# Two residual blocks of attention and experts: the order of work in slots 0 to 2

### What does this kernel compute?

```python
x = x + tanh(g_xattn[0]) * L0_xattn(layernorm(x), ctx, mask)     # product of two matrices rounded to fp8
x = x + tanh(g_ffn[0])   * L0_ffn(layernorm(x), ...)             # 2 of 8 experts for a sequence, then @ w3
x = x + tanh(g_xattn[1]) * L1_xattn(layernorm(x), ctx, ctx)      # causal attention, 16 heads of 16
x = x + tanh(g_ffn[1])   * L1_ffn(layernorm(x), Wr, br, W1, W2)  # 4 of 16 blocks for a token, gelu

# L1_xattn, per head:
scores = q @ k.T * SCALE;  scores = where(causal, -inf, scores)
out = exp(scores - rowmax) / sum(exp(scores - rowmax)) @ v
# L1_ffn:
h = gelu(x @ W1.T, exact) * mask_of_chosen_blocks;  y = h @ W2.T
```

### What was edited?

In slot 0 batch 0's maxima are transposed and copied there, at steps 14 and 12 of the two engines' lists, without the wait for batch 1's copies, into another bank; before, this was at step 2 of slot 1. In slot 1 the heads start at step 3 instead of 7. Behind step 22 of slot 1 two heads of batch 1 (scores, exponential, mask) come in front of the last values of batch 0, and slot 2 starts with the third head. The transposes, copies and split of batch 3's queries, the cast of W2 and its difference (in four parts) move into slot 2. The ones in `vaug` are set by VectorE instead of GpSimd, and two waits at the head of slot 2 move to where they are used. Idle turns are matmuls whose result nobody reads: fewer of them stand ahead of slot 0, and some are added in slot 0 and at the end of slot 1.

```diff
 LAG = 7
+FIRST_LAG = 3
+AHEAD = 2
...
         def max_bank(b):
-            return (5, 6, 5, 0)[b]
+            return (4, 6, 5, 0)[b]
...
-        TRANSPOSES2, COPIES2 = (4, 5, 10, 12), (5, 6, 11, 13)
+        TRANSPOSES2, COPIES2 = (4, 5, 9, 11), (5, 6, 10, 12)
+        TRANSPOSES3, COPIES3 = (6, 8, 10, 12), (7, 9, 11, 13)
...
+        def transposed_later(s):
...
+            return 2 if s == 1 else 3
...
-            return i - LAG if s == 1 else i
+            return i - FIRST_LAG if s == 1 else i + AHEAD if s == 2 else i
...
                 nc.gpsimd.tensor_tensor(first_parts(t)[:, :, 5, :], first_rest(t), first_parts(t)[:, :, 3, :], ALU.subtract).then_inc(qpart_done, 1)
+            inverse_std(2, 2)
+            inverse_std(2, 3)
             W1_rest(1)
-            inverse_std(2, 2)
             query_rest(1)
-            inverse_std(2, 3)
             query_low(1)
-            pool.wait_ge(xatt_ps, B)
-            nc.gpsimd.memset(vaug[:, :, :, HD:2 * HD].rearrange("p t h d -> p (t h) d"), 1.0).then_inc(vones_done, 1)
...
-            pool.wait_ge(in_W2, 16)
-            pool.wait_ge(W2_high, 1)
-            nc.gpsimd.tensor_tensor(W2_l[:].rearrange("p m n -> p (m n)"), raw_w,
-                                    W2_h[:].rearrange("p m n -> p (m n)").bitcast(F32), ALU.subtract).then_inc(W2_low, 1)
+            def causal(u):
+                pool.wait_ge(exp_done, u + 1)
+                diagonal = prob[:, u % NPROB, :].rearrange("p (a q) -> p a q", q=P)[:, 0:3:2, :]
+                where(diagonal, [[0, TB], [1, P]], 0, -1, ALU.is_ge, 0.0).then_inc(prob_done, 1)
...
+            def W2_rest(n):
+                m = slice(2 * n, 2 * (n + 1))
+                pool.wait_ge(in_W2, 16)
+                pool.wait_ge(W2_high, 1)
+                nc.gpsimd.tensor_tensor(W2_l[:, m, :].rearrange("p m n -> p (m n)"), raw_w[:, 2 * D * n:2 * D * (n + 1)],
+                                        W2_h[:, m, :].rearrange("p m n -> p (m n)").bitcast(F32), ALU.subtract).then_inc(W2_low, 1)
...
                 for i in range(STEPS):
-                    if s == 1 and i == 10:
-                        query_rest(3)
+                    if s == 2 and i in (8, 11, 14, 17):
+                        W2_rest((i - 8) // 3)
+                    if s == 2 and i == 4:
+                        query_low(3)
                     if 1 <= s <= B and 0 <= output_step(s, i) < H:
-                        u = H * (s - 1) + output_step(s, i)
...
-                        pool.wait_ge(exp_done, u + 1)
-                        diagonal = prob[:, u % NPROB, :].rearrange("p (a q) -> p a q", q=P)[:, 0:3:2, :]
-                        where(diagonal, [[0, TB], [1, P]], 0, -1, ALU.is_ge, 0.0).then_inc(prob_done, 1)
+                        causal(H * (s - 1) + output_step(s, i))
                 if s == 1:
-                    query_low(3)
+                    query_rest(3)
+                    for n in range(AHEAD):
+                        causal(H + n)
+                    inverse_std(3, 0)
                     block_rows()
-                    inverse_std(3, 0)
...
             query_copy(1, 1)
-            query_norm(3)
-            query_middle(2)
...
             query_copy(1, 3)
-            act.wait_ge(in_W2, 16)
-            act.wait_ge(down_ps, B)
-            nc.scalar.copy(W2_h[:].rearrange("p m n -> p (m n)"), raw_w).then_inc(W2_high, 1)
+            query_norm(3)
...
+            def attention_exp(u):
+                act.wait_ge(score_ps, u + 1)
+                if u >= NPROB:
+                    act.wait_ge(pv_ps, (u - NPROB) // 4 + 1)
+                nc.scalar.activation(prob[:, u % NPROB, :], PS[:, 3 + u % 2, 0:S + P], ACT.Exp, scale=ATT_SCALE).then_inc(exp_done, 1)
...
                 for i in range(STEPS):
-                    if s == 1 and i == 9:
+                    if s == 1 and i == 19:
                         query_high(3)
+                        for n in range(AHEAD):
+                            attention_exp(H + n)
+                    if s == 2 and i == 3:
+                        query_middle(3)
+                    if s == 2 and i in COPIES3:
+                        query_copy(3, COPIES3.index(i))
+                    if s == 2 and i == 5:
+                        act.wait_ge(in_W2, 16)
+                        act.wait_ge(down_ps, B)
+                        nc.scalar.copy(W2_h[:].rearrange("p m n -> p (m n)"), raw_w).then_inc(W2_high, 1)
...
                     if 1 <= s <= B and 0 <= output_step(s, i) < H:
-                        u = H * (s - 1) + output_step(s, i)
-                        act.wait_ge(score_ps, u + 1)
-                        if u >= NPROB:
-                            act.wait_ge(pv_ps, (u - NPROB) // 4 + 1)
-                        nc.scalar.activation(prob[:, u % NPROB, :], PS[:, 3 + u % 2, 0:S + P], ACT.Exp, scale=ATT_SCALE).then_inc(exp_done, 1)
+                        attention_exp(H * (s - 1) + output_step(s, i))
...
                     load_table(ACT.Gelu)
-                if s == 1:
-                    query_middle(3)
-                    for i in range(4):
-                        query_copy(3, i)
...
             ln_apply(x1, 1, B - 1).then_inc(y_last, 1)
+            dve.wait_ge(xatt_ps, B)
+            nc.vector.memset(vaug[:, :, :, HD:2 * HD].rearrange("p t h d -> p (t h) d"), 1.0).then_inc(vones_done, 1)
...
                 n = mark(last)
-                if b + 2 < B:
-                    residual_add(b + 2)
+                if b == 1:
+                    residual_add(3)
...
                 ln_finish(2, TB * b, TB)
+                if b == 0:
+                    residual_add(2)
...
                         max_parts(row_end(s, i, 1))
-                    if s == 0 and i == 9:
+                    if s == 0 and i == 7:
                         query_middle(1)
-                    if s == 1 and i == 2:
+                    if s == 0 and i == 12:
                         max_copy(0)
-                    if s >= 1 and row_end(s, i, 4) is not None:
-                        max_copy(row_end(s, i, 4))
+                    if s == 0 and i == 13:
+                        query_middle(2)
+                    if s >= 1 and row_end(s, i, transposed_later(s) + 1) is not None:
+                        max_copy(row_end(s, i, transposed_later(s) + 1))
...
             pe.wait_ge(x2_done, 2)
-            idle_turns(6, 6)
+            idle_turns(3, 6)
...
             query_transposes(0, 1)
-            idle_turns(2, 6)
...
                 pe.wait_ge(negp_done, b + 1)
-                if b < B - 1:
+                if 1 <= b < B - 1:
...
                 bank7()
+                pe.wait_ge(wr_split, 1)
...
                 if n == 0:
+                    pe.wait_ge(W1_low, C)
+                    pe.wait_ge(blocks_made, 1)
...
                     pe.wait_ge(x2_done, B)
-                if s == 2:
-                    pe.wait_ge(wr_split, 1)
-                    pe.wait_ge(W1_low, C)
-                    pe.wait_ge(blocks_made, 1)
                 if s == 3:
-                    pe.wait_ge(W2_low, 1)
+                    pe.wait_ge(W2_low, 4)
...
                         row_scores(*divmod(row_unit(s, i), 12))
-                    if s == 1 and i == 2:
+                    if s == 0 and i == 12:
+                        idle_turns(3, 7)
+                    if s == 0 and i == 14:
+                        idle_turns(2, 7)
                         max_transposes(0)
-                    if s >= 1 and row_end(s, i, 3) is not None:
-                        max_transposes(row_end(s, i, 3))
+                    if s >= 1 and row_end(s, i, transposed_later(s)) is not None:
+                        max_transposes(row_end(s, i, transposed_later(s)))
...
                         query_transposes(2, TRANSPOSES2.index(i))
+                    if s == 2 and i in TRANSPOSES3:
+                        query_transposes(3, TRANSPOSES3.index(i))
...
                     drop_transposes(s - 2)
+                if s == 1:
+                    for n in range(AHEAD):
+                        scores(1, n)
...
                         hidden(s - 2, m)
+                    if s == 1 and m in (1, 2, 3, 4):
+                        idle_turns(2, 5)
...
                         out_transposes(TB * (s - 1) + m // 2 - 1)
-                    if s == 1 and m < 4:
-                        query_transposes(3, m)
```

### What does the profiler show before the change?

The page is one execution under the profiler, slowest core; times in us unless marked ns, Lnnn a source line. Parts: engine busy times, 40 slices in busy tenths (PEclk is TensorE's granted clock), DMA queues, the critical chain, the costliest instruction groups (busy, mean ns, idle before and its releaser), DMA issues.

```text
span 220.1 us, 4746 instructions
## 1 busy us (share of the span) xinstructions
PE 178.2 (81%) x1773; PEld 135.9 (62%) x1773; DVE 139.6 (63%) x403; ACT 119.2 (54%) x206; POOL 99.2 (45%) x169
## 2 busy tenths in 40 slices
PE   0069749986899867789668889889996999979994
PEld 0046527663567526555455648778795787968893
DVE  4979595706569797787184985758466243755322
ACT  2696765453765966996684442573636635430220
POOL 7651011300687546495835323663447442650451
PEclk9999965699999996999996999999999699999999
DMA  6786999994000310000000000000100000000001
GB/s 197 218 346 147 112 113 112 111 133 142 4 3 1 132 63 0 5 3 2 5 0 0 3 5 3 1 0 4 31 24 0 3 24 6 20 0 27 25 0 48
DMA packets 6490, 11.42 MB, mean 52 GB/s; under 512 B 1700, under 2 KB 5188, under 8 KB 6085
## 3 DMA queue, kind: packets, MB, share of 16 engines
q1 hardware_dynamic: 5317, 10.08, 22.7%
q10 hardware_dynamic: 1088, 1.05, 1.4%
q0 software_dynamic: 64, 0.00, 0.1%
HBM read 6.74 MB, written 1.05 MB: 35 GB/s over the span
## 4 chain that ended last, share of the span: by engine, by line
PE 53%; DVE 20%; ACT 12%; issue 6%; POOL 4%; DMA 3%; SPq 1%; POOLq 0%; DVEq 0%; ACTq 0%
PE PS L1384 7%; PE PS L1316 5%; PE PS L1377 5%; PE PS L1302 4%; PE PS L1217 3%; DVE negm L916 3%; PE PS L1139 3%; PE PS L1080 3%; PE PS L1350 3%; DVE g_h L1008 2%; PE PS L1057 2%; PE PS L1278 2%; ACT swT_s L630 2%; ACT xn L523 2%; PE PS L1281 2%
## 5 line engine op out<-in xcount | busy, mean ns | idle before, releaser
L679 ACT ACTIVATE prob<-PS 128x384 f32<-128x384 f32 x64 | 28.1, 490 | 21.6 <-PE PS L1303 20.8
L916 DVE TENSOR_REDUCE negm<-PS 128x2 f32<-128x512 f32 (+1 forms) x48 | 31.8, 686 | 10.7 <-PE PS L1281 9.9
L506 POOL TENSOR_TENSOR g_l<-cx,g_h 128x256 fp32r<-128x256 f32 x32 | 23.5, 743 | 32.8 <-DVE g_h L1008 32.8
L392 POOL TENSOR_SCALAR_AFFINE_SELECT prob<-prob 128x256 f32<-128x256 f32 x64 | 24.9, 407 | 24.1 <-ACT prob L679 23.9
L694 ACT ACTIVATE cx<-PS 128x256 f32<-128x256 f32 x32 | 12.3, 384 | 37.2 <-PE PS L1377 26.2
L420 POOL TENSOR_TENSOR rstd<-vare,half_neg 128x2 f32<-128x2 f32 x16 | 11.1, 696 | 26.6 <-DVE vare L717 26.6
L1384 PE MATMUL PS<-W_h,g_h 128*128 128x256 f32 x64 | 20.3, 316 | 2.6 <-ACT cx L694 2.3
L1008 DVE CAST g_h<-cx 128x256 fp32r<-128x256 f32 x32 | 11.0, 350 | 14.7 <-ACT cx L694 14.4
L1278 PE MATMUL PS<-caus_b,ident_b 128*128 128x256 bf16 (+1 forms) x48 | 15.1, 314 | 4.9 <-DVE negm L916 3.8
L1384 PE MATMUL PS<-W_l,g_h 128*128 128x256 f32 x64 | 18.2, 284 | 0.0
L1384 PE MATMUL PS<-W_h,g_l 128*128 128x256 f32 x64 | 18.1, 283 | 0.0
(11 more groups left out here) (205 smaller groups left out, 486.3 us busy)
## 6 DMA issues: line engine op xcount, KB each, us to landing
kst<-prob SPq DMA_DIRECT2D x6, 512.0 KB, 17.1
swT_s<-in_swT SPq DMA_DIRECT2D x1, 2048.0 KB, 7.9
x<-in_W1T SPq DMA_DIRECT2D x1, 1024.0 KB, 13.0
x<-in_W2T SPq DMA_DIRECT2D x1, 1024.0 KB, 4.9
out<-x SPq DMA_DIRECT2D x8, 128.0 KB, 1.8
x<-in_x ACTq DMA_DIRECT2D x2, 256.0 KB, 4.4
x<-in_x SPq DMA_DIRECT2D x2, 256.0 KB, 4.0
cx<-in_ctx SPq DMA_DIRECT2D x2, 256.0 KB, 6.2
```

The source lines that it names most:

```text
L392: return nc.gpsimd.affine_select(out=ap, in_=ap, pattern=pattern, base=base, channel_multiplier=mul, compare_op=op, fill=fill)
L506: nc.gpsimd.tensor_tensor(g_l[:, m, :], gT[:, n % 2, :], g_h[:, m, :].bitcast(F32), ALU.subtract).then_inc(g_low, 1)
L679: nc.scalar.activation(prob[:, u % NPROB, :], PS[:, 3 + u % 2, 0:S + P], ACT.Exp, scale=ATT_SCALE).then_inc(exp_done, 1)
L916: nc.vector.tensor_reduce(to, PS[:, n % 2, :].rearrange("p (h k) -> p h k", k=keys), AX.X, ALU.max, negate=True).then_inc(max_done, 1)
```

### How long did it take before?

| | before |
|---|---|
| median of 3 runs | 221.48 us |
| the profiled execution's own time | 221.88 us |
| its span in the trace | 220.1 us |
| TensorE matmuls busy | 178.2 us (81%) |
| TensorE weight loads busy (beside the matmuls) | 135.9 us (62%) |
| VectorE busy | 139.6 us (63%) |
| ScalarE busy | 119.2 us (54%) |
| GpSimd busy | 99.2 us (45%) |
| share of the chain that ended last, by engine | PE 53%, DVE 20%, ACT 12%, issue 6%, POOL 4%, DMA 3% |

### Faster or slower?

Slower: a run takes 3.2% more time than it did.

The kernel became slower: 228.57 us (median of 4 runs, 225.79 to 230.78) against 220.97 us (219.82 to 223.15), a ratio of 1.032 with a 95% interval of 1.0188 to 1.0453. The slowdown is clear of the noise; whether it is over 2% is not. Single executions of every kernel here can run some per cent longer at a lower mean granted clock (after the change 230.78 us at 0.908, the others 225.79 to 228.59 us at 0.938 to 0.951), so the ratios leave such executions out, and where a profile is of one, its clock is given beside it. The profiled executions took 221.88 us before and 228.59 us after, with spans of 220.1 and 226.4 us.

What follows compares the result with a forecast made beforehand. Hand-offs were taken to bound the kernel: the first head waits for batch 0's negated maxima. Terms -5.2 - 0.4 + 2.5 - 1.0 + 1.0 - 0.3 = -3.4 us gave 218.1 from 221.48; predicted 0.3 lower, 217.8, range 214.0 to 221.0.

Steps and rivals of the forecast that it cites:

- forecast 4.1: Up to the end of slot 1: earlier heads 5.2 and fewer idle turns 0.4, longer heads 2.5 back, shorter tail 1.0.
- I add 1.0 us: Slot 2: cost of batch 3's transposes, copies and middle part, W2's cast and differences, partly paid by two heads less.
- 0.3 us for a better clock: Slot 2: the low clock of that stretch (0.92) may improve through the idle turns, saving 0.3 us.
- a cast undisturbed by GpSimd: Batch 0's maxima on VectorE: with the memset and query work moved, the parts should be ready by about 84.6 us.
- 5.6 forecast: Start of the heads: 5.2 us earlier by dropping the wait for batch 1's query copies, perhaps 0.4 by fewer idle turns.
- 2.5 forecast: Batch 0's heads: overlapping almost all of batch 1's row units, their 13.6 us stretch should grow by some 2.5 us.
- The tail of slot 1: The 4.1 us tail loses batch 3's transposes and copies from between the output transposes: 1 us saved.
- The landing: Batch 0's maximum rows reach the query tile at about 88.7 us instead of 93.93, 5.2 us earlier.
- The named danger: Slot 2 bound by ScalarE in order, delaying normalised features and hidden layer: 6 us lost, about 223.5 us; over 2% slower 0.08.

### Why was the prediction wrong?

I predicted 217.8 us with a range of 214.0 to 221.0, faster or no change; the kernel takes 228.57 us against 220.97 (ratio 1.032, 1.0188 to 1.0453). Up to the end of slot 1 the mechanism was right, though it gave 2.34 us where I had forecast 4.1. The step that failed is slot 2, at the term "I add 1.0 us" for the work that moves there, less 0.3 us for a better clock. From the statistics of batch 0 to its hidden layer the kernel took 28.34 us instead of 19.54: 8.80 us lost instead of 0.7. I had priced that work by ScalarE's busy time, and GpSimd's order and its effect on VectorE at nothing. In what follows the first half is the stretch from the statistics of batch 0 to its routing logits, the second half the stretch from there to its hidden layer.

**The main cause** is an order on GpSimd that the prediction did not look at. At the end of slot 1 the change puts the inverse deviation of batch 0, which waits for statistics, in front of the making of `block_of` (3.2 us). GpSimd idles for 5.14 us, then makes `block_of`, and the causal masks of batch 1 stand behind it; TensorE waits 4.23 us for them and then runs 5 us at a granted clock of 0.50. With only this pair put back in its old order the changed kernel took 224.25 us (ratio 1.02), and the first half shrank from 15.38 to 11.35 us, where the kernel before has 10.30. With only this pair swapped in the kernel before, it took 229.17 us (ratio 1.0393); there TensorE also waits for `block_of` itself before it starts batch 1, so that number shows the direction rather than the size. The low clock behind the wait is part of this cost: with the wait kept and 20 idle turns put into it, the first half took 13.42 us instead of 15.38.

**A second cause** is GpSimd's difference of W2, which the change cut in four and placed beside the choice of blocks. I had counted on the same effect elsewhere ("a cast undisturbed by GpSimd": 1.78 us beside a memset, 0.18 without), but gave the differences no price of their own. Small operations of VectorE that took 0.17 to 0.19 us took 1.05 and 1.21 us beside it. Without the differences the second half fell from 12.96 to 11.01 us (the kernel's 226.22 us, ratio 1.0264, does not differ from the whole change's 1.032 beyond the noise). VectorE's work on PSUM was not touched: a cast of 128x512 from PSUM took 0.68 us inside a difference (124.29 us, beside 123.85 to 125.13), as it did before the change. And where the kernel before had the whole difference, 4.53 us from 92.01 us, VectorE ran row maxima from PSUM at 0.69 us each:

```profile
91.07 3.43 DVE L916 TENSOR_REDUCE negm<-PS 128x4 f32<-128x512 f32 x5 [0.27 <-PE PS L1281]
```

So in its old place the difference held up none of VectorE's work; the new place did. The Trainium skill, "SBUF — State Buffer", section "Who interferes with whom", says that VectorE and GpSimd share one pair of ports under an exclusive lock: whoever issues first holds it for the whole instruction. A VectorE operation with two SBUF inputs contends with a GpSimd instruction that reads SBUF, one in a two-port mode with any, and on trn2 a `tensor_reduce` never does. The traces agree: 1.21 us for the `tensor_tensor` that began 0.10 us into a difference of 1.27 us, and 0.69 us for each reduction.

**A third** is the work of batch 3's queries in slot 2; its size is not settled. With it left out, on top of the old order of `block_of` and no differences of W2, the second half went from 11.00 to 8.84 us, and the kernel was at 219.71 us (ratio 0.9902). Of these 2.16 us, 0.98 are mainly one transpose and the wait for ScalarE's copy; 1.18 are the same instructions at another clock, and the trace with 11.00 us is of an execution with a low clock. I had put 1.0 us on all the work moved into slot 2. The four transposes alone are 1.8 us of TensorE, four of 0.45 us.

**Do they add up?** The first half lost 5.08 us, of which the order on GpSimd is 3.0 to 4.0: 15.38 to 11.35 us with only the order put back, 15.16 to 12.16 us where the differences of W2 were left out too. The second lost 3.72. The differences are 1.5 to 1.95 of it. Differences and queries together are 3.68, by two traces at an ordinary clock, both with the old order of `block_of` (12.52 and 8.84 us). The change was 2.34 us ahead when slot 2's features began, so it came out 6.46 us behind at the hidden layer, and 6.3 us at the end of the span. Between 1 and 2 us of the first half were not isolated; with all three edits the two halves still took 20.52 us against 19.54.

**What was right, and where sizes were off.** Batch 0's maxima did stop waiting for the copies of batch 1's queries. The first exponential came 4.4 us earlier, against 5.6 forecast (5.2, and 0.4 for fewer idle turns): the parts were ready at 83.88 us, but TensorE transposed them only at 85.89 us, behind query transposes and idle turns. The heads of batch 0 stretched from 11.75 to 14.12 us, 2.4 us, against 2.5 forecast. The tail of slot 1, from the last values to the statistics, was 1.35 us shorter, against 1.0. The landing was mis-added too: parts at 84.6 us and 3.7 us to the landing give 88.3 us, not the 88.7 that the forecast used. One term was missing: the last values of batch 0 now stand behind the first scores of batch 1, which wait for batch 1's maximum rows, landing at 105.52 us; the last values ran 1.9 us behind the last exponential instead of 0.9. Together: -4.4 + 2.4 + 1.0 - 1.35 = -2.35 us, where the forecast had -4.1.

**The named danger** was right in place and wrong in engine. I named slot 2 and ScalarE. In the stretch of the wait ScalarE was busy for 5.26 of 6.30 us, and yet the normalised features were ready at 114.7 us; TensorE transposed them at 122.34 us, behind values that waited for GpSimd. With idle turns at the end of slot 1 the clock was 1.00 there, as it was without them before the change; then came the standstill of 4.23 us and the clock of 0.50, and the expected 0.3 us turned into a loss.

### What carries over to other kernels?

When a change reorders one engine's list, go through that list for each item that waits for something late, and ask what stands behind it. An item of 3 us without a waiting input belongs in front of such a wait, where the idle time hides it; behind it, it delays everyone that the later items feed. Moving a long GpSimd operation beside a chain of small VectorE operations on SBUF is not free either, even where both engines show slack: the casts and two-input operations of this chain that began beside one lasted until it ended. Beside VectorE's reductions from PSUM the same work cost nothing here.

### What did the runs show of the hardware?

Holding the clock up in one place repaid next to nothing here. After 4.23 us of waiting TensorE ran at a granted clock of 0.50 for 5 us, the lower of its two levels. Twenty idle turns in the wait kept 1.00 and brought the logits 1.96 us nearer, but the kernel took 228.47 us against 228.57 without them, with 0.94 instead of 0.99 granted some 30 us later; the lead of 1.81 us at batch 0's hidden layer was gone at batch 1's. The Trainium skill, "TensorE: Matmul & The Clock Gate", Part 1, says that the throttled state is the default and that activity releases it; the wait and the idle turns agree (0.50 and 1.00), and why the clock was lower later in that run stays open.

The clock also makes the same instructions come out differently from one execution to the next: with identical work up to there, three idle turns took 1.45 us in the trace after the change (clock 0.53 from 82 to 84 us) and 0.81 us in the run with the old order of `block_of` (1.00), and the statistics of batch 0 came at 111.18 and 109.60 us. Comparing stretches that begin at such an event keeps what came earlier out of the account, but not the clock within them.
